# Token tiles' roots as square roots on ScalarE, and keys turned in the latents' bank ahead of the square sums

## The edit

In the first stage the roots of the norms (`rstd`, `rc`) go from GpSimd (add, power -0.5) to ScalarE (Ln, Exp of -0.5 times that). The key rows are turned into `p_k`, the bank of the latents, before the square sums instead of behind the next half group, and VectorE rotates the keys (`turn_keys`) before it scales the tokens. In the token tiles GpSimd's two operations become one Sqrt on ScalarE and a reciprocal on VectorE; GpSimd's scatters stand without roots between them.

```diff
@@ -158,8 +158,7 @@
         hbuf = sb("hbuf", 4 * D)
         stats = sb("stats", T * 6)
         mv = sb("mv", T * 2)
-        eps = sb("eps", 1)
-        minus_half = sb("minus_half", T)
+        eps = sb("eps", 2)
         rstd = sb("rstd", T)
         junk = sb("junk", T * C)
         ssq = sb("ssq", T)
@@ -209,6 +208,7 @@
         kv_mm = sem("kv_mm")
         kv_ready = sem("kv_ready")
         squares_ready = sem("squares_ready")
+        logs = sem("logs")
         rc_root = sem("rc_root")
         y_mm = sem("y_mm")
         prod_ready = sem("prod_ready")
@@ -268,30 +268,13 @@
             step(gp.affine_select(out=ident[:, :], in_=ident[:, :], compare_op=ALU.not_equal, fill=1.0,
                                   base=0, pattern=[[-1, P]], channel_multiplier=1))
             step(gp.memset(ones[:, :], 1.0))
-            step(gp.memset(eps[:, :], 1e-6))
-            step(gp.memset(minus_half[:, :], -0.5))
+            step(gp.memset(eps[:, 0:1], 1e-6))
+            step(gp.memset(eps[:, 1:2], 1e-5))
             for c in range(2):
                 step(gp.memset(kc_one[c * ROPE + C:c * ROPE + KR, :], MAX_SCALE))
             step(gp.memset(kbuf[:, :], 0.0))
             step(gp.memset(caug[:, :], 0.0))
             gp.memset(caug[:, :].rearrange("p (t n) -> p t n", t=T)[:, :, C:C + 1], 1.0).then_inc(consts, 1)
-
-            def rstd_of(n, tiles):
-                gp.wait_ge(stats_ready, (4, T)[n] + n + 1)
-                step(gp.tensor_scalar(rstd[:, tiles], mv[:, :].rearrange("p (t n) -> p t n", n=2)[:, tiles, 1], 1e-5, None,
-                                      ALU.add))
-                gp.tensor_tensor(rstd[:, tiles], rstd[:, tiles], minus_half[:, tiles], ALU.pow).then_inc(rstd_ready, 1)
-
-            def rc_of(q):
-                four = slice(4 * q, 4 * q + 4)
-                gp.wait_ge(squares_ready, q + 1)
-                step(gp.tensor_scalar(rc[:, four], ssq[:, four], 1.0 / C, 1e-6, ALU.mult, ALU.add))
-                gp.tensor_tensor(rc[:, four], rc[:, four], minus_half[:, four], ALU.pow).then_inc(rc_root, 1)
-                gp.wait_ge(rc_root, q + 1)
-
-            rstd_of(0, slice(0, 4))
-            rstd_of(1, slice(4, T))
-            rc_of(0)
             for q in range(QUARTERS):
                 base, rest = q % 2 * ROPE, (1 - q % 2) * ROPE
                 cols = slice(q * QC, (q + 1) * QC)
@@ -303,8 +286,6 @@
                     for tile in (kc_one, kc_pair):
                         gp.tensor_copy(tile[b * ROPE:b * ROPE + C, cols], kraw[kept, :]).then_inc(hi_ready, 1)
                 gp.wait_ge(hi_ready, 6 * q + 6)
-                if q + 1 < QUARTERS:
-                    rc_of(q + 1)
                 for part in (turned, slice(rest, rest + ROPE)):
                     step(gp.tensor_tensor(kr_lo[part, cols], kraw[turned, :], kr_hi[turned, cols], ALU.subtract))
                 for b in range(2):
@@ -321,6 +302,13 @@
                 act.activation(wqs[:, r * D:(r + 1) * D], wqa[:, r * D:(r + 1) * D], ACT.Copy,
                                scale=lnq[:, r:r + 1]).then_inc(scaled, 1)
             act.wait_ge(consts, 1)
+
+            def rstd_of(n, tiles):
+                act.wait_ge(stats_ready, (4, T)[n] + n + 1)
+                act.activation(rstd[:, tiles], mv[:, :].rearrange("p (t n) -> p t n", n=2)[:, tiles, 1], ACT.Ln,
+                               bias=eps[:, 1:2]).then_inc(logs, 1)
+                act.wait_ge(logs, 2 * n + 1)
+                act.activation(rstd[:, tiles], rstd[:, tiles], ACT.Exp, scale=-0.5).then_inc(rstd_ready, 1)
 
             def modulate(t):
                 act.wait_ge(t_mm, t + 1)
@@ -348,7 +336,7 @@
                 else:
                     act.copy(turned_nope[:, (g - 4) * 512:(g - 3) * 512], bank[:, :]).then_inc(b_used, 1)
 
-            act.preload_act_table(ACT.Ln)
+            rstd_of(0, slice(0, 4))
             act.wait_ge(gram_mm, 1)
             act.copy(gram[:, :], p_b[0][:, :]).then_inc(gram_ready, 1)
             act.wait_ge(col_ready, 1)
@@ -358,9 +346,16 @@
                 modulate(4 * q + 2)
                 modulate(4 * q + 3)
                 squares(q)
+                four = rc[:, 4 * q:4 * q + 4]
+                act.wait_ge(squares_ready, q + 1)
+                act.activation(four, ssq[:, 4 * q:4 * q + 4], ACT.Ln, bias=eps[:, 0:1], scale=1.0 / C).then_inc(logs, 1)
+                act.wait_ge(logs, (2, 4, 5, 6)[q])
+                act.activation(four, four, ACT.Exp, scale=-0.5).then_inc(rc_root, 1)
+                if q == 0:
+                    rstd_of(1, slice(4, T))
                 keep_half(2 * q)
                 act.wait_ge(sum_mm, q + 1)
-                act.activation(root[:, :], p_m[:, :], ACT.Ln, bias=eps[:, :], scale=1.0 / QR).then_inc(sum_ready, 1)
+                act.activation(root[:, :], p_m[:, :], ACT.Ln, bias=eps[:, 0:1], scale=1.0 / QR).then_inc(sum_ready, 1)
                 act.wait_ge(sum_ready, q + 1)
                 act.activation(root[:, :], root[:, :], ACT.Exp, scale=-0.5).then_inc(sum_root, 1)
                 act.wait_ge(tok_scaled, q + 1)
@@ -477,13 +472,13 @@
                 turned = slice(base, base + ROPE)
                 v.wait_ge(ld_rope, 32)
                 v.wait_ge(k_mm, q + 1)
-                step.mark(v.tensor_tensor(rot_a[turned, :], p_m[turned, :], cosq[turned, tok], ALU.mult))
+                step.mark(v.tensor_tensor(rot_a[turned, :], p_k[turned, :], cosq[turned, tok], ALU.mult))
                 for dst, from_ in ((base + HALF, base), (base, base + HALF)):
-                    step.mark(v.tensor_tensor(rot_b[dst:dst + HALF, :], p_m[from_:from_ + HALF, :],
+                    step.mark(v.tensor_tensor(rot_b[dst:dst + HALF, :], p_k[from_:from_ + HALF, :],
                                               sinq[from_:from_ + HALF, tok], ALU.mult))
                 if q:
                     v.wait_ge(keys_ready, q)
-                v.tensor_copy(kraw[rest:rest + C, :], p_m[rest:rest + C, :]).then_inc(k_used, 1)
+                v.tensor_copy(kraw[rest:rest + C, :], p_k[rest:rest + C, :]).then_inc(k_used, 1)
                 v.wait_ge(k_used, q + 1)
                 step.settle()
                 v.tensor_tensor(kraw[turned, :], rot_a[turned, :], rot_b[turned, :], ALU.add).then_inc(kraw_ready, 1)
@@ -517,6 +512,7 @@
                                            op1=ALU.subtract)
                 if q < 2:
                     fine_rope(2 * q)
+                turn_keys(q)
                 scale_tokens(q)
                 if q == 0:
                     keep_mods()
@@ -524,7 +520,6 @@
                     change_mods()
                 if q < 2:
                     fine_rope(2 * q + 1)
-                turn_keys(q)
                 fine_tokens(q)
             def out_weights(g):
                 v.wait_ge(ov_mm, g + 1)
@@ -565,7 +560,7 @@
                 q, j = t // 4, t % 4
                 pe.wait_ge(ht_ready, t + 1)
                 if q and j == 0:
-                    pe.wait_ge(kv_ready, q)
+                    pe.wait_ge(k_used, q)
                 for k in range(DK):
                     last = pe.matmul(p_k[:, j * KA:(j + 1) * KA], hT[:, k * S + t * P:k * S + (t + 1) * P],
                                      wkvT[:, k * KA:(k + 1) * KA], start=(k == 0), stop=(k == DK - 1),
@@ -587,7 +582,7 @@
             def sum_products(q):
                 pe.wait_ge(prod_ready, q + 1)
                 if q:
-                    pe.wait_ge(k_used, q)
+                    pe.wait_ge(sum_ready, q)
                 else:
                     pe.wait_ge(col_ready, 1)
                 for m in range(DK):
@@ -596,9 +591,9 @@
 
             def turn_key_rows(q):
                 pe.wait_ge(k_ready, q + 1)
-                pe.wait_ge(sum_ready, q + 1)
+                pe.wait_ge(kv_ready, q + 1)
                 for j in range(4):
-                    last = pe.transpose(p_m[:, j * P:(j + 1) * P], kbuf[:, j * P:(j + 1) * P], ident[:, :])
+                    last = pe.transpose(p_k[:, j * P:(j + 1) * P], kbuf[:, j * P:(j + 1) * P], ident[:, :])
                 last.then_inc(k_mm, 1)
 
             def half_group(g):
@@ -663,6 +658,7 @@
                         turn(4 * q + j + 2)
                 quadratic(q)
                 half_group(2 * q)
+                turn_key_rows(q)
                 sum_products(q)
                 if q == 0:
                     wide_mods()
@@ -670,7 +666,6 @@
                     half_group(2 * q + 1)
                     turn(4 * q + 4)
                     turn(4 * q + 5)
-                turn_key_rows(q)
             half_group(HALVES - 1)
             pe.wait_ge(ld_ov, 32)
             pe.wait_ge(ht_ready, T)
@@ -1113,7 +1108,6 @@
 
         U = 8
         UNITS = 2 * T
-        BETWEEN = 2
         PADG = 16
         PADE = E + 8
         GROUP = ((0, 2), (2, 7), (7, 16))
@@ -1126,8 +1120,8 @@
         ctb = [sb("ctb0", HC), sb("ctb1", HC)]
         stats = sb("stats2", T * 6)
         mv = sb("mv2", T * 2)
-        minus_half = sb("minus_half2", 1)
```

(50 more changed lines are left out.)

## The computation

```python
mod = (silu(c) @ wmod).reshape(1, 6, 1, 256)              # sa, ca, ga, sb, cb, gb
h = layernorm(x) * (1 + ca) + sa                          # x: 2048 tokens x 256
# attention: 16 heads, 64 columns without and 64 with rotation
q = rmsnorm(h @ q_a_w.T, q_a_ln) @ q_b_w.T                # rank 682
c, k_pe = split(h @ kv_a_w.T)                             # 32 latents, 64 rotated columns
kv = rmsnorm(c, kv_a_ln) @ kv_b_w.T
q_pe, k_pe = rope(q_pe, k_pe)
x = x + ga * (softmax(query @ key.T / sqrt(128)) @ v) @ o_w.T
h = layernorm(x) * (1 + cb) + sb
# mixture: scores = sigmoid(h @ gate_w); leave out the best 2 of 4 groups,
# take 6 of the remaining experts, weights normalised to a sum of 1
x = x + gb * (sum over the 6 of w * down(silu(gate(h)) * up(h)) + shared expert(h))
```

## The kernel as it stood

| | before |
|---|---|
| time, median of 3 | 2074.76 us (2073.77 to 2077.56) |
| profiled execution, time | 2070.66 us |
| span of the profile | 2068.8 us |
| TensorE busy | 1915.6 us (93%) |
| VectorE busy | 1357.0 us (66%) |
| ScalarE busy | 1359.8 us (66%) |
| GpSimd busy | 1370.8 us (66%) |
| roots by GpSimd, one token tile | 0.23 and 0.57 us |

### Its profile

The page is one execution under the profiler, slowest core; times in us unless marked ns, Lnnn a source line. Parts: engine busy times, 40 slices in busy tenths (PEclk is TensorE's granted clock), DMA queues, the critical chain, the costliest instruction groups (busy, mean ns, idle before and its releaser), DMA issues. The chain is left out here.

```text
span 2068.8 us, 44728 instructions
## 1 busy us (share of the span) xinstructions
PE 1915.6 (93%) x14050; PEld 1015.8 (49%) x14050; DVE 1357.0 (66%) x2842; ACT 1359.8 (66%) x1878; POOL 1370.8 (66%) x848
## 2 busy tenths in 40 slices
PE   8979999999999999999999999998945499999996
PEld 6623444444444444444444444443833367777765
DVE  5867777777877877787777778771632245555553
ACT  3417888888888888888888888888310135555543
POOL 3427888888888888888888888889566313333330
PEclk9969999999999999999999999999967699999998
DMA  6179970000000000000000000000123429999989
GB/s 236 47 300 406 407 290 0 0 0 0 0 0 0 0 0 0 0 0 0 0 0 0 0 0 0 0 1 1 52 87 125 139 95 333 337 351 342 347 284 289
DMA packets 87874, 231.13 MB, mean 112 GB/s; under 512 B 12048, under 2 KB 45072, under 8 KB 87696
## 3 DMA queue, kind: packets, MB, share of 16 engines
q1 hardware_dynamic: 77072, 200.32, 27.1%
q0 software_dynamic: 10752, 30.16, 3.8%
HBM read 126.33 MB, written 104.10 MB: 111 GB/s over the span
## 5 line engine op out<-in xcount | busy, mean ns | idle before, releaser
L818 POOL TENSOR_TENSOR prob_lo<-prob,prob_hi 128x1024 f16<-128x1024 f32 x512 | 1085.0, 2141 | 246.8 <-ACT prob_hi L841 246.8
L890 DVE TENSOR_REDUCE maxes<-ring 128x1 f32<-128x512 f32 x1024 | 645.2, 684 | 195.1 <-PE ring L992 187.2
L839 ACT ACTIVATE prob<-p_s,prob_scale 128x1024 f32<-128x1024 f32 x512 | 570.3, 1114 | 261.6 <-PE p_s L1026 260.2
L841 ACT ACTIVATE prob_hi<-p_s,prob_scale 128x1024 f16<-128x1024 f32 x512 | 570.3, 1114 | 0.0
L992 PE MATMUL ring<-kr_hi,qr_hi 64*128 64x512 f16 x1024 | 380.2, 386 | 13.4 <-DVE qc_hi L877 7.5
L992 PE MATMUL ring<-kc_pair,qc_hi 64*128 64x512 f16 x1024 | 376.1, 385 | 0.0
L1317 POOL DMA_INDIRECT ranked_out<-y,dest x128 | 122.7, 959 | 268.1 <-DVE y L1612 265.8
L1026 PE MATMUL p_s<-qr_lo,kr_hi 64*128 64x512 f16 x1024 | 293.2, 377 | 0.0
L1026 PE MATMUL p_s<-qr_hi,kr_lo 64*128 64x512 f16 x1024 | 283.4, 378 | 0.0
L1026 PE MATMUL p_s<-qr_hi,kr_hi 64*128 64x512 f16 x1024 | 250.6, 382 | 1.5 <-ACT prob_hi L841 1.4
L1026 PE MATMUL p_s<-qc_lo,kc_one 33*128 33x512 f16 x1024 | 248.3, 379 | 0.0
(11 more groups left out here) (248 smaller groups left out, 2610.3 us busy)
## 6 DMA issues: line engine op xcount, KB each, us to landing
w<-in_experts SPq DMA_DIRECT2D x128, 608.0 KB
expert_rows<-zeros SPq DMA_DIRECT2D x129, 544.0 KB, 7.9
rows<-expert_rows SPq DMA_DIRECT2D x128, 136.0 KB
got<-ranked_out SPq DMA_DIRECT2D x16, 768.0 KB, 10.4
wqb<-in_wqb SPq DMA_DIRECT2D x8, 768.0 KB, 5.7
cbar<-in_woT SPq DMA_DIRECT2D x1, 2048.0 KB, 16.7
ranked_out<-y,dest POOLq DMA_INDIRECT x128
out<-x SPq DMA_DIRECT2D x16, 128.0 KB, 3.7
```

The costliest lines, as they stand in the source:

```text
L818: gp.tensor_tensor(prob_lo[s % NB][:, :], prob[s % 2][:, :], prob_hi[s % NB][:, :], ALU.subtract).then_inc(lo_ready, 1)
L839: act.activation(prob[s % 2][:, :], p_s[s % 2][:, :], ACT.Exp, bias=prob_scale[:, :], scale=SCALE / W_SCALE)
L841: act.activation(prob_hi[s % NB][:, :], p_s[s % 2][:, :], ACT.Exp, bias=prob_scale[:, :], scale=SCALE / W_SCALE).then_inc(p_ready, 1)
L890: v.tensor_reduce(maxes[:, at:at + 1], bank[:, :], AX.X, ALU.max).then_inc(ring_used, 1)
```

## Timing with the edit

About level: a run takes 0.21% more time than it did.

The changed kernel took 2078.61 us (median of 27 executions, 2072.09 to 2084.30), the kernel before 2073.80 us (27, 2064.32 to 2078.14). The ratio is 1.0021, 95% interval 1.0012 to 1.0029: slower by about 4.4 us, where 2 us faster was forecast. The profiled execution's span is 2078.6 us. One execution of either kernel moves by some microseconds, so what follows compares distances inside a profile rather than spans.

A forecast was written before the change was run, and what follows sets the result against it. The prediction took TensorE to pace the first stage (19.22 us busy in 20 us) and left attention, over 1,300 us, unchanged. First stage and token tiles gain 1 us each: 2074.8 - 1 - 1 = 2072.8 us, range 2065 to 2081.

The forecast's parts named there:

- the term for the token tiles: Token tiles: second burst starts perhaps 2 us earlier, but the pause mostly just shifts, so 1 us gained.
- one of its two strongest ways to the other side: Token tiles: first twelve scatters, now back to back, pause the engines, about 2081 us; slower by over 0.2% had chance 0.23.
- GpSimd's roots as a hold-up: Token tiles: GpSimd's two root operations, 0.23 and 0.57 us a tile, delay scatters; second burst 1504.1 us, slots by 1501.8.
- Square roots on ScalarE, reciprocals on VectorE: Token tiles: square roots fit ScalarE's 1.5 us gaps, table loads nearly; VectorE gets sixteen reciprocals of about 0.2 us.
- The first stage: First stage: GpSimd's end at 114.0 us gives way to TensorE and VectorE's tail at about 112.7 us; about 1 us gained.
- the key rows coming in time: First stage, second quarter: key rows ready at 51.7 us, before the half group ends at 52.5 us, so no further TensorE stall.

## Afterwards

### Why the forecast was wrong

**The main cause.** The changed kernel is slower because its first twelve scatters, no longer parted by GpSimd's arithmetic for the norms' roots, run back to back inside the token tiles (one every 1.26 us) and bring the other engines to a halt there. ScalarE stood still for 7.1 us with its input ready, VectorE twice for 5.6 us together, and the slots of the second burst (the addresses its rows are sent to) came 31.0 us behind those of the first instead of 22.6 us. With the old spacing put back, by arithmetic on GpSimd whose result nobody reads, and nothing else undone, the kernel took 2071.2 us instead of 2078.6 us (ratio to before 0.9992, interval 0.9979 to 1.0005, against 1.0021, 1.0012 to 1.0029), and the 31.0 us fell to 23.3 us. With the twelve scatters moved out of the tiles, the second slots came after 22.5 us.

**The step that failed** is the term for the token tiles. The forecast of 2072.8 us, 2 us faster, said that the pause during the second burst mostly just shifts, counted 1 us gained for the tiles, and put a pause during the first burst at nothing. The changed tiles with the old first stage took 6.6 us more than before (ratio 1.0032, interval 1.0024 to 1.0041). The twelve scatters bring a pause of their own, and it sits inside the tiles, where it holds up the chain from tile to slots on which the second and third burst wait. Little of it is won back behind: 8.3 us were lost up to the second slots, and 5.8 us were still lost at the third. The forecast had named this very thing as one of its two strongest ways to the other side, at 2081 us, but had left it out of the sum, so the measured 2078.6 us lies in its range of 2065 to 2081 us by that rival and not by its sum. The profile before already showed both halves of it: 17 scatters in 20 us and TensorE busy for 4.85 us of them during the second burst, and a first burst spread over 20 us by 0.8 us of roots between its pairs.

**GpSimd's roots as a hold-up.** The forecast read the 2.3 us between the second slots and their first scatter as a delay to be won. It was won, 0.3 us remain, but the slots themselves came 8.3 us later, counted from the first ones. What looked like a cost on GpSimd was also what kept the scatters apart.

**Square roots on ScalarE, reciprocals on VectorE.** The forecast expected them to fit nearly without cost. Right: with the first burst held back they cost the tiles nothing that shows (22.5 us from first to second slots, against 22.6 us). With the old spacing, first to third slots took 81.9 us against 80.6 us; a kernel without these roots shows 80.5 and 81.9 us in two profiles, so no cost of theirs is shown there either.

**The first stage.** Forecast was 1 us gained, by attention starting sooner. The changed stage with the old tiles took 2070.2 us, ratio 0.9978 (0.9968 to 0.9989), some 4.5 us gained. The sign was right, but not by the mechanism as far as profiles show it: attention started at 114.8 us in both profiles of that kernel, where two of the three profiles with the old stage have 114.4 and 114.5 us. The forecast rested on the key rows coming in time for TensorE to turn them. That held in the second quarter, where they end at 51.4 us, before the half group's end at 53.4 us, since GpSimd is no longer beside them (0.25 us an operation and not 1.15 us). It failed in the third. There GpSimd's subtractions, now earlier, meet VectorE's work on the modulation, as the changed kernel's timeline shows:

```profile
63.72 1.13 DVE L410 TENSOR_SCALAR gate_sign<-mod 128x256 f32<-128x256 f32 x1
...
66.12 1.32 DVE L412 TENSOR_TENSOR mod<-mod,gate_sign 128x256 f32<-128x256 f32 x1
```

```profile
75.48 0.20 DVE L438 COPY kbuf<-cbar 128x64 f32<-128x64 f32 x1 [2.96 <-ACT rc L353]
```

```profile
77.33 1.12 PE L596 MATMUL p_k<-ident,kbuf 128*128 128x128 f32 x4 [2.77 <-DVE kbuf L441]
```

The operation of the first line took 0.29 us before, and the eight of this kind took 7.6 us in all and not 2.9 us. So the latents are copied late, at 70.8 us. The root that scales them, on ScalarE, follows 4.1 us behind the end of that copy, 2.6 us of it two table loads, and VectorE waits 2.96 us for it. The key rows end at 77.3 us, TensorE waits 2.77 us and then works at 0.60 of its clock over the next 4 us (1.12 us for four transposes, 0.60 us otherwise). The last quarter starts 5.0 us later than before (88.1 and 83.1 us), and GpSimd ends the stage at 114.4 us and not sooner than the 114.0 us of before. The Trainium skill, "SBUF — State Buffer", section "SBUF: two separate sides", says that GpSimd and some of VectorE's operations share a port pair that one of them holds for a whole instruction. The trace agrees in kind: VectorE's operations of 0.29 to 0.43 us last about as long as GpSimd's of about 1.2 us beside them, 1.13 to 1.32 us. So the change moved this conflict from the key rows to the modulation and did not remove it. Why the timed gain is nonetheless 4.5 us is open: no profile shows it in the first stage, and two profiles of one and the same kernel differ by 5.2 us at the end of that stage, with granted clocks of 0.96 and 0.91 over the first 40 us.

**The sum.** The stage's 4.5 us gained and the tiles' 6.6 us lost make 2.1 us lost, each with about 2 us of uncertainty; together they measured 4.4 us (ratio 1.0021, interval 1.0012 to 1.0029), so they add up within their intervals.

**What stays open** is what the engines wait for while scatters are in flight. The profile names no engine and no data for these waits; only the scatters' presence and density in time are shown to cause them. In both kernels with the dense first burst ScalarE went on 0.8 us after the burst's last packet, which fits packets in flight rather than GpSimd's issuing, which had ended 1.9 us before; no run separates the two. The Trainium skill, "Runtime: NRT & Kernel Launch", section "Instruction fetch mechanics", says that each engine's sequencer fetches its instructions by a DMA queue of its own, in blocks of 16 KiB, and that this is mostly hidden. In this case one instruction queue moved 29 packets of 0.48 MB in all, near that size each, and a fetch held up behind the scatters' packets would fit engines that stop with their inputs ready. The packets' times, as far as the trace records them, do not bear this guess out. In the changed kernel an instruction packet ran between 1490 and 1492 us and the next only behind 1499 us, so none landed in the 6 us before ScalarE went on at 1498.1 us. In the kernel before, none ran between 1524 and 1558 us, while ScalarE ended waits of 9.4 and 10.9 us there, at 1535.1 and 1546.3 us. The cause stays open.

### What to carry to other kernels

Work that delays an indirect DMA may be what keeps its burst from holding up the other engines. Before such work is taken out, look for another burst in the same trace and at what the other engines do in it, and ask whether the new one falls into a chain that later bursts wait for. If it does, keep the scatters apart (here 0.8 us of idle arithmetic between pairs was enough), and count the pause as a cost and not as something that shifts. When a change takes GpSimd's work away from beside one VectorE operation, other operations get it as their neighbour: follow GpSimd's work to its new place.

### What the runs showed of the hardware

- Indirect scatters issued every 1.26 us by GpSimd held up the other engines: ScalarE's long waits began 9.9 us behind the first scatter in the changed kernel's first burst (1481.05 and 1491.0 us) and 13.0 us behind it in the second burst of before. VectorE's first such wait began after 8.4 us in the changed kernel. Two scatters followed by 0.8 us of arithmetic, twelve over some 20 us, brought no such wait, neither in the kernel before nor with the spacing put back.
- The pause grew with the burst: 55.4 to 59.2 us lie between second and third slots behind 30 scatters (38 us of issue), 73.9 us behind 42 (53 us of issue).
- The first stage of one and the same program ended 5.2 us apart in two executions (114.40 and 119.57 us), with granted clocks of 0.96, 0.96, 0.96 and 0.91, 1.00, 0.88 over its three parts; the same eight multiplications took 3.63 and 5.53 us.
